# Twelve row slots, zero products at stage openings, and an earlier expert choice in the last two attention steps

## The chip, the cores and the metric

The kernel runs on one core of one Trainium2 chip. The metric is the device time of one execution in microseconds (us). Engines are named as in the profile: PE is TensorE (matmuls), PEld its weight loads, DVE VectorE, ACT ScalarE, POOL GpSimd, SP the engine that here only issues DMAs. PE's clock has two levels, 1.2 and 2.4 GHz, which the profile shows as a granted clock of 0.50 and 1.00.

## What is computed

2048 tokens of width 128 go through three residual blocks (a macaron block):

```
x = x + 0.5 * ffn(layernorm(x))          # mixture of experts
x = x + attention(layernorm(x))          # linear attention
x = x + 0.5 * ffn(layernorm(x))          # the same experts again
ffn(x):       logits = x @ Wr + br; p = softmax(logits); e = argmax(p)
              out = (gelu(x @ W1[e] + b1[e]) @ W2[e] + b2[e]) * max(p)      # 8 experts, hidden 512
attention(x): q, k, v, g = x @ Wq.T, x @ Wk.T, x @ Wv.T, x @ Wg.T           # 8 heads of 16
              q, k = rope(q), rope(k)
              o = (q.(k^T v) * s + sum v) / (q.(sum k) * s + S) + conv5(v) + b
              out = (o * g) @ Wo.T
```

A sequence of attention has 256 tokens, so there are 8 of them.

## The kernel before, in words

**Experts.** Each token needs one expert only. Tokens are sorted by expert into tiles of 128 rows; 23 tiles (`NT`) are always enough. `experts(f)` runs the 23 tiles, for f = 0 ahead of attention and f = 1 behind it. A tile n passes `turn(n)` (PE transposes the rows, L1171), `turned_high` (ACT, L463) and `turned_low` (DVE, L865: the low half of a split of the rows into two f16 numbers), `hidden(n)` (PE, twelve f16 products, L1183 to L1185), `gelu` (ACT, L469), `project(n)` (PE, four f32 products that count as eight, L1196), `y_out` (ACT). For f = 1 DVE then adds the rows back (`add_rows`, L881) and POOL scatters the tile to the output (L424). PE goes turn(i + 3), hidden(i + 2), project(i), for each i; turns, hidden parts and projections of the first tiles come in the order turn 0, hidden 0, turn 1, turn 2, hidden 1.

**Slots and queues.** The rows of a tile lie in one of `RX` = 8 slots of `ringX`. For f = 0 POOL fills them by gathers (L392). For f = 1 SP does by plain DMAs (`load_rows`, L320), after it has read the tile's first row from a table (`value_load`, L318). The slot of tile n is free once tile n - 8 is placed in the output, since the scatter reads the tile's destinations, and `add_rows` its rows, from the slot. SP waits for that in `wait_slot_x`. Expert weights lie in a ring of 6; SP loads some, DVE copies the others (`copy_weights`, L874 and L875, each behind a register load that shows as "issue"); in the second stage DVE copies for all of the ten middle tiles.

**Placing for the second stage.** Tokens are chosen and placed in three groups, `GROUPS1`: 8, 4 and 4 blocks of 128 tokens, as attention finishes them. A group needs: its sums (`stats`, `deviations`, `scales`), its transposed rows (`raw_of_step`, `raw_copy`), logits (`logits_of_group`, L1134), the choice (`choose`: seven small DVE operations), `probability` (ACT, an exponential with its own function table), `weigh`, `ranks` (PE), `place1` (DVE, ends in `pos1`), `payload` (ACT writes normalized rows). Then POOL scatters one block after another to `rows1` (L418). SP may load the first five tiles (`EARLY`) of the second stage when the first two groups are scattered, and the next ones when the third is and DVE has written `rowtab` again.

**Attention.** Four steps a = 0 to 3 of two sequences each. PE: `norm_attention` (transposes), `means`, `keys`, `values_by_rows`, `queries`, `conv` (five taps), `keys_values`, `gates`, `denominators`, `turn_reciprocals`, `numerators`, `output`. DVE: `add_ffn` (adds the experts' output, read back by 16 POOL gathers, L399), `rope_k`, `rope_q`, `mask_kv`, `invert`, `scale_q`, `gate_mix`, `add_attention`. Steps are pipelined: in the loop a, PE makes queries and keys of step a + 1 beside numerators and output of a. Every engine's order is written out by hand, and each waits on semaphores.

**Zero products.** `keep_busy(count)` multiplies zeros into a bank that nobody reads, to keep PE occupied (L1124).

## Time and profile before

| | us |
|---|---|
| median of 3 runs (213.26 to 215.24) | 214.81 |
| the profiled execution | 213.58 |
| its span, first to last instruction | 211.8 |
| PE busy | 179.2 (85%) |
| DVE busy | 128.4 (61%) |
| ACT busy | 107.2 (51%) |
| POOL busy | 90.3 (43%) |
| mean granted clock | 0.921 |

All times below count from the start of the span. The stages, read off the trace: preparation and first choice to 29 us, experts(0) 29 to 76, attention 77 to 140, the last choice and the opening of experts(1) to 162, experts(1) on to 202, and the last scatters. Shares of busy time are means over stages with different limits, so each term must be read in its own stage. In the timeline an entry has its start, its duration, the engine, the source line, what it writes from what, and in brackets the idle time of that engine just before, with what ended it.

### The profile page before, as it was taken

To read this page: it belongs to the slowest core of one execution; us is meant where nothing else is said; L and a number is where in the kernel's file an instruction comes from. 1 tells how busy PE (TensorE), PEld (TensorE's weight loads), DVE (VectorE), ACT (ScalarE), POOL (GpSimd) and SP (SyncE) were. 2 spreads that over 40 slices of the span, in tenths; PEclk is the share of its full clock that TensorE was granted. 3 is DMA by queue.
4 is the path that set the end of the run, shared out by engine and by line. 5 is a ranking of instruction groups with operands and counts; after the bars stand their busy time and mean duration, and the time that the engine had idled before them with its cause. 6 is when DMAs were issued, how large, how long until landed. Compare 5 with 4: busy or idle time off the path is not lost.

```text
span 211.8 us, 4808 instructions
## 1 busy us (share of the span) xinstructions
PE 179.2 (85%) x1569; PEld 145.3 (69%) x1569; DVE 128.4 (61%) x481; ACT 107.2 (51%) x260; POOL 90.3 (43%) x129
## 2 busy tenths in 40 slices
PE   7999958999999957998999896965879998898910
PEld 3754428999999946566768693733369988898900
DVE  0979945334242668487999959898676765233210
ACT  3567654455556764112442476476444655565510
POOL 6083077777612756700000001775522656354550
PEclk9999995899999995899999999996767999999995
DMA  6999734477764541269999100112621132221000
GB/s 171 364 394 364 280 136 150 152 208 266 172 255 169 157 111 37 52 215 387 379 378 376 36 0 0 51 53 96 218 55 49 47 85 75 57 54 41 16 22 0
DMA packets 22284, 32.46 MB, mean 153 GB/s; under 512 B 2650, under 2 KB 13022, under 8 KB 22260
## 3 DMA queue, kind: packets, MB, share of 16 engines
q1 hardware_dynamic: 16080, 25.25, 33.7%
q0 software_dynamic: 2496, 4.70, 8.7%
q10 hardware_dynamic: 3684, 2.21, 3.7%
q8 instruction: 13, 0.21, 0.4%
q14 instruction: 11, 0.09, 0.1%
HBM read 11.38 MB, written 14.41 MB: 122 GB/s over the span
## 4 chain that ended last, share of the span: by engine, by line
PE 46%; DVE 19%; DMA 17%; issue 6%; POOL 5%; ACT 2%; SPq 1%; POOLq 1%; ACTq 0%
PE bank L1196 12%; DMA ringX<-rows 5%; DMA out<-ybuf,ringX 5%; POOL w1f L399 3%; DMA x<-x_in 3%; PE bank L1184 3%; PE bank L1183 3%; PE bank L1185 3%; PE bank L1171 2%; PE bank L1124 2%; PE bank L1261 2%; PE bank L1262 2%; PE bank L1263 2%; PE bank L1134 2%; DVE inrow L757 2%
## 5 line engine op out<-in xcount | busy, mean ns | idle before, releaser
L1196 PE MATMUL bank<-ring,act 128*128 128x128 f32 x304 | 43.9, 290 | 0.0
L1196 PEld LDWEIGHTS bank<-ring,act 128*128 128x128 f32 x304 | 38.7, 200 | 0.0
L418 POOL DMA_INDIRECT rows<-pay,pos x16 | 15.5, 971 | 49.6 <-DVE pos L782 45.5
L424 POOL DMA_INDIRECT out<-ybuf,ringX x23 | 24.9, 1083 | 25.3 <-DVE ybuf L881 19.9
L469 ACT ACTIVATE act<-bank 128x512 f32<-128x512 f32 x46 | 27.5, 598 | 12.0 <-PE bank L1185 10.0
L865 DVE TENSOR_TENSOR xl<-bank,xh 128x128 f16<-128x128 f32 x46 | 13.3, 289 | 32.5 <-ACT xh L463 32.2
L1183 PE MATMUL bank<-xh,ring 128*128 128x128 f16 x152 | 30.1, 232 | 1.7 <-DVE xl L865 1.6
L392 POOL DMA_INDIRECT ringX<-rows,idx x23 | 23.0, 1000 | 17.2 <-DVE idx L766 9.1
L1184 PE MATMUL bank<-xl,ring 128*128 128x128 f16 x152 | 30.1, 232 | 0.0
L1185 PE MATMUL bank<-xh,ring 128*128 128x128 f16 x152 | 30.1, 232 | 0.0
L463 ACT CAST xh<-bank 128x128 f16<-128x128 f32 x46 | 12.2, 265 | 30.0 <-PE bank L1171 30.0
L399 POOL DMA_INDIRECT w1f<-sorted_y,pos x16 | 15.6, 978 | 15.0 <-DMA sorted_y<-ybuf 10.7
L874 DVE COPY ring<-table 128x1024 f16 x25 | 11.0, 438 | 15.5 <-issue 14.5
L1171 PE MATMUL bank<-cf,ringX 128*128 128x128 f32 x46 | 13.8, 299 | 6.8 <-DMA ringX<-rows 4.2
L1183 PEld LDWEIGHTS bank<-xh,ring 128*128 128x128 f16 x152 | 15.8, 104 | 2.3 <-issue 1.2
L1184 PEld LDWEIGHTS bank<-xl,ring 128*128 128x128 f16 x152 | 15.9, 105 | 0.6
L1185 PEld LDWEIGHTS bank<-xh,ring 128*128 128x128 f16 x152 | 15.9, 105 | 0.0
L1124 PE MATMUL bank<-warm 128*128 128x512 f16 x43 | 14.6, 479 | 1.3 <-POOL eps L361 1.3
L672 DVE BATCH_NORM_STATS2 bn<-x 128x6 f32<-128x128 f32 x48 | 10.2, 278 | 5.3 <-DMA x<-x_in 5.0
L1171 PEld LDWEIGHTS bank<-cf,ringX 128*128 128x128 f32 x46 | 6.8, 149 | 9.4 <-DMA ringX<-rows 5.2
L491 ACT ACTIVATE ybuf<-bank,ringX 128x128 f32<-128x128 f32 x23 | 10.6, 462 | 1.9 <-PE bank L1196 1.9
L881 DVE SCALAR_TENSOR_TENSOR ybuf<-ringX,ybuf 128x128 f32<-128x128 f32 x23 | 8.1, 352 | 5.0 <-ACT ybuf L491 3.8
(232 smaller groups left out, 415.7 us busy)
## 6 DMA issues: line engine op xcount, KB each, us to landing
rows<-padrow SPq DMA_DIRECT2D x4, 2128.0 KB, 15.9
ring<-table SPq DMA_DIRECT2D x13, 512.0 KB, 3.1
w1f<-w_in SPq DMA_DIRECT2D x4, 512.0 KB, 8.4
table<-w_in SPq DMA_DIRECT2D x4, 512.0 KB, 11.7
ringX<-rows SPq DMA_DIRECT2D x23, 66.5 KB, 1.9
sorted_y<-ybuf ACTq DMA_DIRECT2D x7, 192.0 KB, 3.3
x<-x_in SPq DMA_DIRECT2D x4, 256.0 KB, 5.5
rows<-xn SPq DMA_DIRECT2D x4, 256.0 KB, 5.3
```

Source lines behind the costliest of these rows:

```text
L392: nc.gpsimd.indirect_dma_start(out=ringX[:, n % RX, 1:D + 1], out_offset=None, in_=rows0, in_offset=bass.IndirectOffsetOnAxis(ap=idx[:, n: ...
L399: nc.gpsimd.indirect_dma_start(out=yback[:, t, :], out_offset=None, in_=sorted_y[0:tiles * P, :], in_offset=bass.IndirectOffsetOnAxis(ap=p ...
L418: nc.gpsimd.indirect_dma_start(out=rows1, out_offset=bass.IndirectOffsetOnAxis(ap=pos1[:, t:t + 1], axis=0), in_=pay[:, t, :], in_offset=N ...
L424: nc.gpsimd.indirect_dma_start(out=out, out_offset=bass.IndirectOffsetOnAxis(ap=ringX[:, n % RX, IDX:IDX + 1].bitcast(U32), axis=0), in_=y ...
L469: nc.scalar.activation(act[:, n % RING, :], bank[n % RING][:], ACT.Gelu, scale=1.0 / WSCALE).then_inc(gelu_ready, 1)
L865: nc.vector.tensor_tensor(xl[:, n % RING, :], bank[6 + n % 2][:, 0:P], xh[:, n % RING, :], ALU.subtract).then_inc(xl_ready, 1)
L1124: nc.tensor.matmul(bank[4][:], warm[:, 0:P], warm[:], start=True, stop=True)
L1171: nc.tensor.transpose(bank[6 + n % 2][:, 0:P], ringX[:, n % RX, 1:D + 1], ident).then_inc(tile_turned, 1)
L1183: nc.tensor.matmul(o, hi, xh[:, r, :], start=True, stop=False)
L1184: nc.tensor.matmul(o, hi, xl[:, r, :], start=False, stop=False)
L1185: last = nc.tensor.matmul(o, lo, xh[:, r, :], start=False, stop=True)
L1196: last = nc.tensor.matmul(o, act[:, n % RING, c * P:(c + 1) * P], weights_of(n)[1][:, c * P:(c + 1) * P], start=False, stop=(c == HC - 1))
```

## The change

Six edits. (1) `RX` goes from 8 to 12. (2) PE: zero products are added. 12 instead of 8 stand ahead of the first experts; three stand between turn and hidden of a stage's first tile, and for f = 0 four more behind that; 4, 4 and 3 around `norm_attention(0)` and `means(0)`. (3) PE: project(0) of a stage goes ahead of turn 3 and hidden 2. (4) Attention's opening: DVE's `low_attention(0)` no longer stands behind the arrival of blocks 6 and 7 and the sums of the second step, and ACT's `means(0)` goes ahead of `deviations`. (5) The last two attention steps are re-ordered on DVE, PE and ACT: the first group's choose, weigh and place1 go ahead of `rope_q(3)` and `gate_mix(2)`, the first two raw transposes move forward, logits go ahead of values_by_rows, the second group's sums ahead of `invert(3)`, `payload` is cut in halves, and an exponential's table is loaded ahead of its use. POOL waits for half a payload only. (6) SP reads two row numbers ahead of each wait for scatters, and loads one of the two weight sets of the early tiles later, between row loads.

```
-RING, RW, RX, RY = 3, 6, 8, 6
+RING, RW, RX, RY = 3, 6, 12, 6
 # SP
             sp.wait_ge(tables_ready, 2)
-            for i in range(EARLY):
-                load_weights(NT + i)
+            ahead = [row_of(NT + i) for i in range(2)]
+            load_weights(NT + 1)
             for g, count in enumerate((8, 4)):
                 sp.wait_ge(scattered[g], 16 * count)
-            for i in range(EARLY):
+            for i in range(2):
+                load_rows(NT + i, ahead[i])
+            for i in range(2, EARLY):
+                load_weights(NT + i)
                 load_rows(NT + i)
             sp.wait_ge(tables_ready, 3)
+            ahead = [row_of(NT + EARLY + i) for i in range(2)]
             sp.wait_ge(scattered[2], 16 * 4)
 # ACT
             experts(0, first_norms)
             norm_attention(0)
+            means(0)
             deviations(U_ATT + 1)
-            means(0)
...
             spread(2)
             raw_copy(4, 0, 5)
+            means(3)
             deviations(U_F1)
             raw_copy(5, 1, 5)
+            nc.scalar.activation(spare[:, 3:4], eps[:], ACT.Exp)
+            payload(0, 0, 4)
             values(3)
-            nc.scalar.activation(spare[:, 3:4], eps[:], ACT.Exp)
-            payload(0)
             probability(1, 0, 8, ld1)
+            payload(0, 4, 8)
+            nc.scalar.activation(spare[:, 4:5], eps[:], ACT.Sqrt)
             gates(3)
-            nc.scalar.activation(spare[:, 4:5], eps[:], ACT.Sqrt)
-            spread(3)
             raw_copy(6, 2, 5)
             deviations(U_F1 + 1)
-            payload(1)
+            spread(3)
+            nc.scalar.activation(spare[:, 8:9], eps[:], ACT.Exp)
             probability(2, 8, 4, ld1)
+            payload(1, 8, 12)
 # DVE, opening of attention
-            arrive(1)
+            add_ffn(4, 6)
             low_attention(0)
+            add_ffn(6, 8)
+            stats(U_ATT + 1)
             norm_attention(1)
 # DVE, behind the loop over a = 0, 1 (the loop's own order is kept)
+            scales(U_F1, 2)
+            scale_q(2)
+            choose(1, *GROUPS1[0], 2, ld1, hot1[0])
+            weigh(1, *GROUPS1[0], pay[:, 0:8, COEF])
+            place1(0)
+            gate_mix(2)
+            rope_q(3)
+            add_attention(2)
+            mask_kv(3)
+            v.wait_ge(x_updated, 3)
+            stats(U_F1 + 1)
+            invert(3)
             scales(U_F1 + 1, 2)
             choose(2, *GROUPS1[1], 2, ld1, hot1[1])
+            scale_q(3)
+            weigh(2, *GROUPS1[1], pay[:, 8:12, COEF])
+            place1(1)
             gate_mix(3)
-            place1(1)
-            weigh(2, *GROUPS1[1], pay[:, 8:12, COEF])
             add_attention(3)
 # PE, experts
                 turn(n0)
+                keep_busy(3)
                 hidden(n0)
+                if f == 0:
+                    keep_busy(4)
                 turn(n0 + 1)
                 turn(n0 + 2)
                 hidden(n0 + 1)
+                project(n0)
                 for i in range(NT):
...
-                    project(n0 + i)
+                    if i:
+                        project(n0 + i)
 # PE, ahead of and behind experts(0)
-            keep_busy(8)
+            keep_busy(12)
...
             experts(0)
+            keep_busy(4, 2)
             norm_attention(0)
+            keep_busy(4, 2)
             means(0)
+            keep_busy(3, 2)
 # PE, step 2 (raw_of_step(0) now stands ahead of means(3), raw_of_step(1) behind keys(3))
+            turn_reciprocals(2)
+            logits_of_group(0)
+            values_by_rows(3)
+            numerators(2)
+            conv(3, 0)
+            ranks(1, GROUPS1[0][1], hot1[0])
+            keys_values(3)
+            conv(3, 1, 2)
+            output(2)
+            conv(3, 3)
+            gates(3)
+            conv(3, 4)
             raw_of_step(2)
+            denominators(3)
+            logits_of_group(1)
             turn_reciprocals(3)
-            logits_of_group(1)
+            ranks(2, GROUPS1[1][1], hot1[1])
             numerators(3)
-            ranks(2, GROUPS1[1][1], hot1[1])
             output(3)
```

## Rows read from the trace of the kernel before

**Rows 1.** The page's line of PE's granted clock, 40 slices, in tenths.

```profile
PEclk9999995899999995899999999996767999999995
```

**Rows 2.** The chain that ended last, experts(1): start, duration, what.

```profile
164.56 3.60 DMA out<-ybuf,ringX
...
168.32 1.76 DMA ringX<-rows
```

**Rows 3.** Waits of SP's queue: total us, times, longest.

```profile
SPq L320 <- DMA out<-ybuf,ringX: 13.3, 8, 3.5
```

**Rows 4.** Timeline of DVE in experts(1): the low half of each tile.

```profile
163.04 0.29 DVE L865 TENSOR_TENSOR xl<-bank,xh 128x128 f16<-128x128 f32 x1 [0.49 <-ACT xh L463]
...
164.84 0.28 DVE L865 TENSOR_TENSOR xl<-bank,xh 128x128 f16<-128x128 f32 x1
...
168.41 0.28 DVE L865 TENSOR_TENSOR xl<-bank,xh 128x128 f16<-128x128 f32 x1
...
170.78 0.29 DVE L865 TENSOR_TENSOR xl<-bank,xh 128x128 f16<-128x128 f32 x1 [0.52 <-ACT xh L463]
...
177.92 0.28 DVE L865 TENSOR_TENSOR xl<-bank,xh 128x128 f16<-128x128 f32 x1
...
181.54 0.29 DVE L865 TENSOR_TENSOR xl<-bank,xh 128x128 f16<-128x128 f32 x1 [2.91 <-ACT xh L463]
...
192.22 0.29 DVE L865 TENSOR_TENSOR xl<-bank,xh 128x128 f16<-128x128 f32 x1 [1.07 <-ACT xh L463]
...
194.99 0.29 DVE L865 TENSOR_TENSOR xl<-bank,xh 128x128 f16<-128x128 f32 x1 [2.05 <-ACT xh L463]
```

**Rows 5.** PE in windows: from:to, length, busy (count), granted clock, DMA share, GB/s.

```profile
31.90:38.50 6.60, 5.90 (x43) 0.50 0.37 126
79.80:86.30 6.50, 5.04 (x31) 0.50 0.16 40
154.80:161.50 6.70, 5.60 (x43) 0.50 0.21 55
```

**Rows 6.** Timelines of PE and DVE at attention's opening.

```profile
79.05 0.35 DVE L915 SCALAR_TENSOR_TENSOR x<-w1f,coef,x 128x128 f32<-128x128 f32 x1 [0.79 <-DMA w1f<-sorted_y,pos]
...
82.92 0.69 DVE L935 TENSOR_TENSOR t<-bank,cf 128x512 f32<-128x512 f32 x1 [0.54 <-PE bank L1255]
...
88.52 1.28 DVE L935 TENSOR_TENSOR t<-bank,cf 128x512 f32<-128x512 f32 x2
...
81.35 0.29 PE L1253 MATMUL bank<-wah,xah 128*128 128x128 f16 x1 [1.46 <-DVE xal L972]
```

**Rows 7.** Waits of DVE from 117 to 141 us: total, times, longest.

```profile
DVE lt L699 <- PE bank L1134: 1.7, 1, 1.7
DVE qn L1004 <- PE bank L1339: 0.8, 2, 0.5
DVE den L997 <- PE bank L1332: 0.3, 1, 0.3
DVE x L1019 <- PE bank L1355: 0.2, 1, 0.2
```

**Rows 8.** Timelines of POOL, DVE and PE between attention and experts(1).

```profile
131.43 1.00 POOL L418 DMA_INDIRECT rows<-pay,pos  x1 [41.61 <-DVE pos L782]
...
145.56 0.96 POOL L418 DMA_INDIRECT rows<-pay,pos  x1 [0.30 <-issue]
...
140.88 0.68 DVE L1019 TENSOR_TENSOR x<-bank,x 128x512 f32<-128x512 f32 x1
...
147.71 3.59 PE L1124 MATMUL bank<-warm 128*128 128x512 f16 x8
```

**Rows 9.** Timeline of ACT: the exponential's table for the second group.

```profile
138.47 1.28 ACT L449 ACT_TABLE_LOAD   x1
```

**Rows 10.** All of one line's instructions: duration in ns min/median/max, first to last start.

```profile
L874 DVE COPY ring<-table x25: 426/427/554, 28.9 to 177.2; 128x1024 f16 x25
L424 POOL DMA_INDIRECT out<-ybuf,ringX x23: 980/982/1240, 162.2 to 204.1; - x23
```

More of the change, by code:

```diff
@@ L353, in _ @@
                     sp.wait_ge(fixed_ready, 1)
-                load_rows(NT + i)
+                load_rows(NT + i, ahead[i - EARLY] if i < EARLY + 2 else None)
             for s in range(RY):
@@ L910, in other_tiles, with add_ffn @@
                     add_rows(NT - 1)
-            def add_ffn(t0):
-                for t in range(t0, t0 + 4):
+            def add_ffn(t0, t1):
+                for t in range(t0, t1):
                     v.wait_ge(back_done[t], 16)
@@ L1061, in _ @@
             invert(0)
-            for a in range(3):
+            for a in range(2):
                 if a == 0:
                     arrive(2)
-                elif a == 1:
+                else:
                     norm_attention(3)
-                else:
-                    scales(U_F1, 2)
                 scale_q(a)
-                if a == 2:
-                    choose(1, *GROUPS1[0], 2, ld1, hot1[0])
                 rope_q(a + 1)
@@ L1074, in _ @@
                     norm_attention(2)
-                elif a == 2:
-                    weigh(1, *GROUPS1[0], pay[:, 0:8, COEF])
-                    place1(0)
                 gate_mix(a)
                 mask_kv(a + 1)
-                if a < 2:
-                    low_attention(a + 2)
+                low_attention(a + 2)
                 add_attention(a)
@@ L1120, in _, with keep_busy @@
         def _(pe):
-            def keep_busy(count):
+            def keep_busy(count, b=4):
                 for _ in range(count):
-                    nc.tensor.matmul(bank[4][:], warm[:, 0:P], warm[:], start=True, stop=True)
+                    nc.tensor.matmul(bank[b][:], warm[:, 0:P], warm[:], start=True, stop=True)
             def raw_turn(k, t0, b):
@@ L1415, in _ @@
             for a in range(3):
-                if a == 2:
-                    raw_of_step(1)
                 queries(a + 1)
-                if a == 2:
-                    turn_reciprocals(a)
-                values_by_rows(a + 1)
-                if a == 2:
-                    logits_of_group(0)
-                    conv(a + 1, 0)
-                else:
+                if a < 2:
+                    values_by_rows(a + 1)
                     conv(a + 1, 0)
@@ L1428, in _ @@
                     conv(a + 1, 1, 2)
-                numerators(a)
-                keys_values(a + 1)
-                if a == 2:
-                    ranks(1, GROUPS1[0][1], hot1[0])
-                    conv(a + 1, 1, 2)
-                if a == 1:
-                    norm_attention(3)
-                conv(a + 1, 3)
-                if a == 0:
-                    norm_attention(2)
-                gates(a + 1)
-                output(a)
-                denominators(a + 1)
-                if a < 2:
+                    numerators(a)
+                    keys_values(a + 1)
+                    if a == 1:
+                        norm_attention(3)
+                    conv(a + 1, 3)
+                    if a == 0:
+                        norm_attention(2)
+                    gates(a + 1)
+                    output(a)
+                    denominators(a + 1)
+                    if a == 1:
+                        raw_of_step(0)
                     means(a + 2)
-                conv(a + 1, 4)
-                if a < 2:
+                    conv(a + 1, 4)
                     keys(a + 2)
-                if a == 1:
-                    raw_of_step(0)
+                    if a == 1:
+                        raw_of_step(1)
+            turn_reciprocals(2)
[10 more added lines that the diff above has]
+            conv(3, 4)
             raw_of_step(2)
+            denominators(3)
+            logits_of_group(1)
             turn_reciprocals(3)
-            logits_of_group(1)
+            ranks(2, GROUPS1[1][1], hot1[1])
             numerators(3)
-            ranks(2, GROUPS1[1][1], hot1[1])
             output(3)
```

30 lines of the change are left out of this document (16 added, 14 removed).

## The prediction, made before the changed kernel ran

> **What bounds the kernel now.** I read PE's granted clock in the page first, then the chain of waits, then the timelines of the engine that each stage waits for. The page's clock line shows four dips, each about one slice and a half long [rows 1]. In windows fitted to three of them PE is granted 0.50, its lower level, while it is 78% to 89% busy: real work at half rate [rows 5]. The fourth, 145 to 151 us, holds mainly eight zero products, 3.59 us long [rows 8]. Ahead of each dip PE had been waiting in pieces at a stage's opening.
>
> In experts(1) the chain leaves PE and runs through DMAs: the scatter of a finished tile takes 3.60 us, and a row load behind it 1.76 us [rows 2]. SP waited for scatters 8 times, 13.3 us in total [rows 3]. How much of that reaches the end is read from the low halves, which DVE makes once per tile. Undisturbed they are 1.80 us apart; three times they are 2.37, 3.62 and 2.77 us apart [rows 4]. These are tiles 9, 14 and 21.
>
> Between 117 and 141 us DVE is the engine with the least idle time, 3.0 us in five waits [rows 7]; its order decides when the last attention result is added to x at 140.88 us [rows 8], and from there a chain of small DVE operations leads to the first low half of experts(1).
>
> **The change, part by part**, against the profiled execution (213.58 us, span 211.8).
>
> *1. Twelve slots.* With 8, the slot for tile i + 8 must be placed, loaded and turned within four tile times behind project(i), 4 x 1.8 = 7.2 us. In the chain's first loop, scatter and load ran from 164.56 to 170.08 [rows 2], and the same chain has 1.7 us of ACT, DVE and queue ahead of the scatter: 7.2 us, so it just fails, and longer loops fail by more. With 12 there are eight tile times, 14.4 us, against at most about 10 us in the second loop. All three gaps close: (2.37 - 1.80) + (3.62 - 1.80) + (2.77 - 1.80) = **-3.4** [rows 4]. At least 0, if something else is late by as much at the same tiles; nothing more than 3.4 is there. I take -3.4. The next thing in line is a ybuf slot, six tiles or 10.8 us behind: the loop to "placed" is about 5.3 us, so it holds. In the first ten tiles DVE, with a copy of weights per tile, runs at the same 1.80 us as PE, so it can't catch up on a late start, but doesn't add to it either.
>
> *2. Opening of experts(0).* In the dip PE was busy 5.90 us at half rate [rows 5]; at full rate that is 2.95 us. The zero products (twelve ahead, three and four between the first tile's parts) fill nearly all of the waits for the first gathers, so I expect no fall. Four of them stand ahead of turn 1 and delay the second tile by some 0.2 us, and PE then waits for DVE and gathers for another 0.3. **-2.4**; bounds 0 (the clock falls all the same) and -2.95. Project 0 moved ahead costs nothing: its bias, weights and gelu are ready while PE waits for rows of tile 3. The read-back gathers and stores behind it follow PE, so this gain passes on to attention.
>
> *3. Opening of attention.* Before, keys(0) began at 81.35 us, released by the low half, which stood behind the adding of block 7 at 79.05 and the sums [rows 6]. Without these DVE can do it as soon as ACT has copied, so PE starts at about 80.3, behind three zero products. At full rate its 5.04 busy us [rows 5] need 2.5. Then DVE binds: the sums of step 1 now come behind the low half, so the normalized blocks are 0.6 us later, and `rope_k(0)`, which began at 82.92, stays there; 2.0 us of it and the next low half, 0.6, bring `rope_q(0)` to 85.5 instead of 88.52 [rows 6]. **-3.0**; bounds -1.0 (clock falls, only the earlier start stays) and -3.6 (both in full).
>
> *4. The last two attention steps.* The work of DVE between 117 us and the last add is the same, so the gain is in idle time. The wait of 1.7 us for the first group's logits shrinks to about 0.6: the wait of PE between two raw transposes goes, and logits stand ahead of values_by_rows. The other waits, 1.3 us, mostly go, since outputs and denominators are asked for later. New: gate_mix(3) no longer has place1 and weigh behind it, so DVE stands about 1.2 us for the last output product, and about 0.3 elsewhere. 3.0 - 2.1 = **-0.9** for the add at 140.88 [rows 7, 8]. Bounds: -3.0 with no idle time left, +1.2 if the old waits stay and the new one is added. ACT's table load, 1.28 us [rows 9], moves behind spread(3) and ends just ahead of the second choice; it is covered by choose and scale_q(3). The Trainium skill (ScalarE: Activation LUTs, Rules for kernel authors) budgets about 2.7 us for each switch of sets. By that the second exponential would come 1.4 us later and this part would end at about +0.3; the row has less than half of that duration.
>
> POOL's first scatter is released about 3.5 us earlier (131.43 to about 128), since 1.9 us of rope and 1.7 us of waiting leave its path. The twelve scatters, 1.27 us each, then end at about 144 instead of 146.5 [rows 8]. That frees SP early, but the first low half needs DVE, whose chain is only 0.9 us earlier, so the other 1.6 us lie beside it. SP's two read-ahead row numbers and the weight load moved past a row load shorten the second tile's wait by 1 us; the weights of the fourth tile land some 4 us ahead of use.
>
> *5. Opening of experts(1).* DVE waited 0.49 us for tile 5 [rows 4], which goes, and about 0.2 of a wait for tile 1: **-0.7**, at most -1.2. PE waits for DVE several times here, and I expect one more dip of the clock, as before. While it lasts DVE sets the pace for three tiles and PE at half rate for perhaps one: **+0.5**, bounds 0 and +2.5 (the dip lies wholly in tiles that PE needs; half of 5.60 busy us [rows 5] is 2.8). The eight zero products behind the last ranks end by 150.4 even at half rate, ahead of need.
>
> Sum: -3.4 - 2.4 - 3.0 - 0.9 - 0.7 + 0.5 = -9.9, so 203.7 for an execution like the profiled one. The median of the runs shown is 1.2 us above that; if the dips fall differently from run to run, fewer of them also mean less of this, so I add half: **204.3 us**.
>
> **The rivals.**
>
> *A. The clock falls all the same in one or both of the first two openings.* For: PE still waits there, and the dip at 154.8 came after a stretch in which it was busy for about two thirds. Against: with the added products less than a fifth of either stretch is idle. Price +2.4 and +2.0; one of them gives 206.5, both 208.7. Chance 0.17.
>
> *B. The tail of attention gives nothing and the dip in experts(1) costs its full price.* For: this is the part with the most moved waits, worked out to tenths. Price 0.9 + 2.0: 207.2. Chance 0.14.
>
> *C. The slots are not what held the tiles* (the slot wait is replaced at once by SP's queue or by POOL's). For: scatters already take 3.6 to 4 us and POOL is one queue. Against: SP's waits in this stretch name the scatters and nothing else [rows 3], and POOL idles in each tile time. Price +3.4: 207.7. Chance 0.05.
>
> *D. Copies of weights held by scatters.* For the first ten tiles DVE has no slack, so every hold would lengthen a tile; at a whole scatter, 0.98 us, ten copies cost 9.8 us and the time would be 214.1, no change. Against: 25 copies took 426 to 554 ns, median 427, while scatters stretched from 0.98 to 1.24 us [rows 10]; POOL gives way, and it has the room. The Trainium skill (SBUF — State Buffer, Who interferes with whom) says that of a VectorE copy in a two-port mode and a GpSimd operation the one that starts second is blocked for the whole of the other. Chance 0.01.
>
> *E. Slower.* One mechanism: PE's clock, in experts(1). Zero products and project 0 shift where PE waits; if PE then never earns the full level back in the stretch in which DVE paces it, every tile takes about 3.4 us instead of 1.8. A dip twice as long as seen costs 3 us more; slower than before it gets from about seven tiles at half rate beyond the forecast (7 x 1.6 = 11 us): 215.5. Nothing in the clock line shows a dip longer than 7 us while PE has work [rows 1, 5]. Chance 0.02.
>
> That leaves 0.61 for the forecast.
>
> **How the numbers follow.** The forecast's own bounds (parts 2 to 5 off by a few tenths each, the median anywhere between +0 and +1.2) give 202.0 to 206.0. To hold 8 in 10 the range takes in rivals B and C, and A but for its end: **201.5 to 208.3**. About 1% (2.1 us) can be told from no change: faster 0.97, within 1% 0.02, slower 0.01 to 0.02; I write 0.96, 0.02 and 0.02.
>
> **What would show it.** Clock line: dips at 32 and 80 us gone; one may stay between 135 and 160. SP's queue: no wait for scatters that a turn sees; low halves of experts(1) 1.8 us apart from tile 4 to 22. First scatter about 9 us earlier than 131.4 by the span (3.5 + 5.4), the last attention add at about 134.6. A first low half of experts(1) at about 145.8; if it comes later, part 4 is wrong. A mean clock below 0.92 would make parts 2 and 3 wrong.

## The result, and the profile after

The changed kernel took 204.97 us in the median of four runs (204.68 to 205.9), the kernel before, run beside it, 215.03 (213.26 to 217.02). The ratio is 0.9566 (95% interval 0.9497 to 0.9635): 4.3% faster. The execution profiled below took 204.85 us. Medians here and below are of all runs, while ratios leave out those more than 1.5% above the fastest of their kernel.

The page of the changed kernel: its span, PE's granted clock in 40 slices, and the shares of the chain that ended last.

```profile
span 203.0 us, 4859 instructions
...
PEclk9999999999999999999999999855599999999975
...
PE 61%; DVE 17%; DMA 7%; issue 5%; POOL 3%; ACT 2%; POOLq 1%; ACTq 0%
```

Against [rows 1] the dips at 32 and 80 us are gone, and so are the two between 144 and 162. In their place stands one, from 130 to 147 us, that begins six us *ahead* of the last attention add. I laid the two profiled executions over each other by events that both have, and so read the 8.8 us by stage:

| stretch | before, us | after, us | difference | predicted |
|---|---|---|---|---|
| start to the first gather | 26.60 | 26.07 | -0.5 | 0 |
| first gather to the 13th low half of experts(0) | 26.34 | 24.08 | -2.3 | -2.4 |
| to the start of `rope_q(0)` | 35.58 | 33.37 | -2.2 | -3.0 |
| to the first attention add | 15.57 | 15.58 | 0.0 | 0 |
| first to last attention add (the tail of attention) | 36.79 | 37.53 | +0.7 | -0.9 |
| to the first low half of experts(1) | 11.22 | 11.43 | +0.2 | 0 |
| first to fifth low half | 8.68 | 8.81 | +0.1 | about -0.2, with the next row's first tiles |
| fifth low half to the last scatter | 43.33 | 38.51 | -4.8 | -3.4 |
| last scatter to the end | 7.69 | 7.62 | -0.1 | 0 |

The first row is the arrival of the input and no part of the change: in the changed kernel run again the same stretch was 27.34 us.

PE in windows of the changed kernel. Columns: from:to, length, busy time of PE, PEld, DVE, ACT and POOL with their counts, granted clock, DMA share, GB/s. The first two windows are the openings of experts(0) and of attention, the third is the new dip.

```profile
30.00:37.00 7.00, 6.23 (x74) 5.41 (x75) 3.69 (x10) 3.38 (x9) 5.24 (x6) 1.00 0.60 214
74.00:81.00 7.00, 5.94 (x50) 3.67 (x48) 4.86 (x22) 3.42 (x13) 3.26 (x5) 1.00 0.27 70
130.30:147.50 17.20, 14.25 (x46) 7.86 (x47) 11.97 (x64) 9.18 (x21) 7.34 (x9) 0.50 0.21 68
```

Where 43 and 31 pieces ran at 0.50 [rows 5], now 74 and 50 run at 1.00. The third window is 17 us at 0.50, the lower level, 1.2 GHz.

What SP still waits for in the ring of rows (total us, times, longest), and the low halves of experts(1) on DVE:

```profile
SPq L324 <- DMA out<-ybuf,ringX: 5.0, 6, 1.5
```

```profile
156.87 0.29 DVE L877 TENSOR_TENSOR xl<-bank,xh 128x128 f16<-128x128 f32 x1
...
158.00 0.28 DVE L877 TENSOR_TENSOR xl<-bank,xh 128x128 f16<-128x128 f32 x1
...
159.53 0.29 DVE L877 TENSOR_TENSOR xl<-bank,xh 128x128 f16<-128x128 f32 x1
...
161.33 0.28 DVE L877 TENSOR_TENSOR xl<-bank,xh 128x128 f16<-128x128 f32 x1
...
173.78 0.29 DVE L877 TENSOR_TENSOR xl<-bank,xh 128x128 f16<-128x128 f32 x1 [1.06 <-ACT xh L472]
```

SP still waits 5.0 us for scatters (13.3 in [rows 3]), but no turn does: from the seventh low half (159.53) to the last (188.04) all stand 1.76 to 1.80 us apart, and the gaps of 2.37, 3.62 and 2.77 us of [rows 4] are gone. Two gaps are *shorter* than the steady one: 1.13 and 1.53 us, behind the fifth and sixth low half. Before, these two were 2.26 and 1.80.

The tail of attention: numerators(3), output(3), the DVE operation between them and the last add.

```profile
131.06 2.08 PE L1368 MATMUL bank<-qn,kvm 128*128 128x256 f32 x4 [0.32 <-DVE qn L1016]
...
133.59 0.88 DVE L1024 SCALAR_TENSOR_TENSOR att<-bank,vbias,gate 128x256 f32<-128x256 f32 x2 [0.63 <-DVE run L795]
...
134.52 2.07 PE L1377 MATMUL bank<-wattn,att 128*128 128x128 f32 x8 [1.39 <-DVE att L1024]
...
136.63 0.69 DVE L1031 TENSOR_TENSOR x<-bank,x 128x512 f32<-128x512 f32 x1 [2.17 <-PE bank L1377]
```

The two groups of products take 2.08 and 2.07 us, and DVE stands 2.17 us ahead of the add. Ahead of L1024 it stands 0.63 us; the profile names DVE's own L795 there, but that had ended at 132.96, and what ended last was the numerators, at 133.14. The waits of DVE from 112 to 136.7 us (total, times, longest), to be read beside [rows 7], whose sum is 3.0:

```profile
DVE x L1031 <- PE bank L1377: 2.2, 1, 2.2
DVE lt L711 <- PE bank L1151: 0.6, 1, 0.6
DVE att L1024 <- DVE run L795: 0.6, 1, 0.6
```

The first scatter of a placed block starts at 123.06 us, where it was 131.43 [rows 8].

### The profile page after: what moved, and what is told of

The parts are those of the page before. It is cut to its first block, busy times and chain, and to the rows that moved or that the text cites. A ratio compares the mean times of both kernels' runs of the same rounds, so it can differ in the third digit from the quotient of the medians.

```text
span 203.0 us, 4859 instructions
## 1 busy us (share of the span) xinstructions
PE 179.4 (88%) x1594; PEld 142.5 (70%) x1594; DVE 128.9 (64%) x481; ACT 107.2 (53%) x261; POOL 89.9 (44%) x129
## 4 chain that ended last, share of the span: by engine, by line
PE 61%; DVE 17%; DMA 7%; issue 5%; POOL 3%; ACT 2%; POOLq 1%; ACTq 0%
PE bank L1213 18%; PE bank L1200 5%; PE bank L1201 4%; PE bank L1202 4%; PE bank L1141 4%; PE bank L1151 3%; PE bank L1188 2%; PE bank L1368 2%; PE bank L1283 2%; PE bank L1285 2%; PE bank L1284 2%; DMA x<-x_in 2%; DMA sorted_y<-ybuf 2%; PE bank L1377 2%; DMA ringX<-rows,idx 2%
## 5 line engine op out<-in xcount | busy, mean ns | idle before, releaser
L1213 PE MATMUL bank<-ring,act 128*128 128x128 f32 x304 | 42.1, 282 | 0.0
L1213 PEld LDWEIGHTS bank<-ring,act 128*128 128x128 f32 x304 | 36.9, 192 | 0.0
L1200 PE MATMUL bank<-xh,ring 128*128 128x128 f16 x152 | 27.4, 219 | 3.3 <-issue 3.0
L877 DVE TENSOR_TENSOR xl<-bank,xh 128x128 f16<-128x128 f32 x46 | 13.3, 288 | 25.5 <-ACT xh L472 24.1
L1202 PE MATMUL bank<-xh,ring 128*128 128x128 f16 x152 | 27.4, 219 | 0.0
L1201 PE MATMUL bank<-xl,ring 128*128 128x128 f16 x152 | 27.4, 219 | 0.0
L1141 PE MATMUL bank<-warm 128*128 128x512 f16 x68 | 22.0, 459 | 1.3 <-POOL eps L369 1.3
L886 DVE COPY ring<-table 128x1024 f16 x25 | 12.0, 482 | 15.1 <-issue 13.9
L1200 PEld LDWEIGHTS bank<-xh,ring 128*128 128x128 f16 x152 | 14.8, 98 | 5.3 <-issue 4.6
L1201 PEld LDWEIGHTS bank<-xl,ring 128*128 128x128 f16 x152 | 14.8, 98 | 0.3
L1202 PEld LDWEIGHTS bank<-xh,ring 128*128 128x128 f16 x152 | 14.9, 98 | 0.0
L1188 PE MATMUL bank<-cf,ringX 128*128 128x128 f32 x46 | 12.7, 280 | 1.3 <-DMA ringX<-rows,idx 1.3
L1141 PEld LDWEIGHTS bank<-warm 128*128 128x128 f16 x68 | 7.7, 118 | 8.2 <-issue 3.8
```

The costliest lines, as they stand in the source:

```text
L877: nc.vector.tensor_tensor(xl[:, n % RING, :], bank[6 + n % 2][:, 0:P], xh[:, n % RING, :], ALU.subtract).then_inc(xl_ready, 1)
L1141: nc.tensor.matmul(bank[b][:], warm[:, 0:P], warm[:], start=True, stop=True)
L1188: nc.tensor.transpose(bank[6 + n % 2][:, 0:P], ringX[:, n % RX, 1:D + 1], ident).then_inc(tile_turned, 1)
L1200: nc.tensor.matmul(o, hi, xh[:, r, :], start=True, stop=False)
L1201: nc.tensor.matmul(o, hi, xl[:, r, :], start=False, stop=False)
L1202: last = nc.tensor.matmul(o, lo, xh[:, r, :], start=False, stop=True)
```

## The experiments

**My theory**: slots, zero products and the dip of the clock in the tail account for the whole difference; the changes of order by themselves for next to nothing. The rivals: the openings gained by the moved instructions (project(0), the low half ahead of the arrival of blocks 6 and 7); the tail lost by its new order, not by the clock; or the earlier scatters carried a gain that something else ate. In the stage figures below each profiled execution is measured between the same events as in the table above. Three sets of kernels ran on three chips, each with the kernel before: medians 213.99 (13 runs), 214.8 (7) and 215.35 us (7). The profiled execution is one of a kernel's runs and in several cases the slowest of them (212.41 us beside a median of 208.8 in the first below), so effects are read from stages and not from its total.

**Slots.** First the changed kernel with the old number:

```
-RING, RW, RX, RY = 3, 6, 12, 6
+RING, RW, RX, RY = 3, 6, 8, 6
```

> The changed kernel with 8 row slots again, all else as changed. Theory (slots hold three tiles of experts(1)): low halves again have three gaps well over 1.8 us, the queue of SP names the scatters, and the time is 204.97 + 3.4 = 208.4 us (207.9 to 209.2). Rival (the other edits took the pressure off the slots): 205.0 to 205.8. Rival (an earlier opening makes the slots bind harder): 209.5 or more.

Measured: 208.8 us (206.07 to 212.41; ratio to before 0.9715, 0.954 to 0.9889). From the fifth low half to the last scatter it took 43.10 us, 4.6 more than with twelve. SP's waits and the low halves:

```profile
SPq L324 <- DMA out<-ybuf,ringX: 11.9, 8, 4.3
```

```profile
164.30 0.28 DVE L877 TENSOR_TENSOR xl<-bank,xh 128x128 f16<-128x128 f32 x1
...
167.26 0.29 DVE L877 TENSOR_TENSOR xl<-bank,xh 128x128 f16<-128x128 f32 x1 [1.09 <-ACT xh L472]
...
174.41 0.28 DVE L877 TENSOR_TENSOR xl<-bank,xh 128x128 f16<-128x128 f32 x1
...
177.91 0.29 DVE L877 TENSOR_TENSOR xl<-bank,xh 128x128 f16<-128x128 f32 x1 [1.64 <-ACT xh L472]
...
185.03 0.29 DVE L877 TENSOR_TENSOR xl<-bank,xh 128x128 f16<-128x128 f32 x1 [1.07 <-ACT xh L472]
...
188.48 0.29 DVE L877 TENSOR_TENSOR xl<-bank,xh 128x128 f16<-128x128 f32 x1 [2.73 <-ACT xh L472]
```

The gaps are back, 2.96, 3.50 and 3.45 us; over 1.78 that is (1.18 + 1.72 + 1.67) = 4.6 us, the whole difference of the stretch. They are longer than in the kernel before; the tiles ahead of them now come sooner, which would explain it, but no run separates that.

Then the kernel before with twelve, and nothing else:

```
-RING, RW, RX, RY = 3, 6, 8, 6
+RING, RW, RX, RY = 3, 6, 12, 6
```

> The kernel before with 12 row slots and nothing else. Theory: the three gaps go, 3.4 us less than before: 211.6 us against 215.0. If slots only pay together with the earlier opening, less than 1 us.

Measured: 212.55 us (209.59 to 213.54, ten runs) beside 213.99 (208.73 to 217.23, thirteen). The ratio of 1.0044 (0.9945 to 1.0143) settles nothing, as runs of the kernel before reach from 208.73 to 217.23, and the 211.6 us expected were missed. The stretch itself is clear: 39.60 us instead of 43.33, -3.7. The total of the profiled execution (212.88) gained only 0.7, because in it the clock fell in other places too:

```profile
PEclk9978997999999995999999999655785999999995
```

The dip in slices 29 to 31 began at 133.2 us, and from the first to the last attention add it took 39.85 us instead of 36.79. So a falling clock in the tail needs none of the change's new order, nor its zero products. The part of the slots is settled: about 3.7 us alone, 4.6 within the changed kernel.

**Zero products.** The changed kernel without those that were added:

```
-                keep_busy(3)                 # between turn and hidden
-                if f == 0:
-                    keep_busy(4)
...
-            keep_busy(12)
+            keep_busy(8)
...
-            keep_busy(4, 2)                  # around norm_attention(0), means(0)
-            keep_busy(4, 2)
-            keep_busy(3, 2)
```

> The changed kernel without any of the added zero products (the twelve ahead of the first experts are eight again, the 3 and 4 within a stage's opening and the 4, 4, 3 at attention's opening are gone). Theory (they hold the clock): both first dips are back, each at granted clock 0.50 for some 6.7 us; +2.1 for the first and +1.4 to +2.4 for the second: 208.5 to 209.5 us. Rival (the orders of project 0 and of the low half fill the openings by themselves): no dip, 204.8 to 205.3. A third dip in experts(1)'s opening would add up to 1 us to either.

Measured: 208.03 us (206.25 to 209.68; 0.9734, 0.9609 to 0.9859), a little under the 208.5 to 209.5 expected. Clock line, and the windows of its dips:

```profile
PEclk9999995899999996799999999856699999999995
```

```profile
31.50:38.20 6.70, 5.82 (x43) 5.64 (x44) 2.74 (x9) 2.01 (x6) 5.11 (x6) 0.50 0.49 169
79.40:86.20 6.80, 6.15 (x36) 4.80 (x37) 5.36 (x19) 2.71 (x10) 3.99 (x5) 0.50 0.17 46
```

And the reverse, the kernel before with the same zero products and nothing else (the lines above with the signs turned):

> The kernel before with the added zero products alone (12 for 8 ahead of the first experts, 3 in both openings, 4 more for f = 0, and 4, 4, 3 at attention's opening). Theory (these alone hold the clock in the first two openings, and the orders add little): no dip near 32 and 80 us; the twelfth low half of experts(0) comes 24.1 us behind the first gather instead of 26.3, attention's first add another 1.5 to 2.2 us nearer; 214.8 - 4.2 = 210.6 us. Rival (project 0 and the low half's place are needed with them): dips stay or less than 2 us of gain, 213 us.

Measured: 209.92 us (207.36 to 211.56; 0.9676, 0.9564 to 0.9788).

```profile
PEclk9999999999999999999999997558599999999995
```

```profile
31.50:38.20 6.70, 6.18 (x69) 5.12 (x67) 3.55 (x10) 3.30 (x9) 5.18 (x6) 1.00 0.49 169
79.40:86.20 6.80, 6.44 (x54) 4.52 (x55) 5.54 (x13) 2.78 (x10) 5.17 (x6) 1.00 0.20 51
```

The four kernels make a square. From the first gather to the first attention add they take, with neither 77.49 us (before), with the zero products alone 73.24, with the moved instructions alone 77.82, with both 73.03. In this square the zero products carry the whole gain of both openings, 4.25 and 4.79 us; the moved instructions alone made it 0.3 us longer, within what single profiles differ by. How much they differ the other kernels show: the one before with twelve slots, also without the zero products, took 75.98 us for the same stretch, with a first dip of 4 us instead of 7; the eleven executions with them took 72.58 to 74.48. So the size is good to a microsecond or two, the direction holds in each of them. Which of the added products are needed was not tried. The total of this profiled execution (211.56 us, the slowest of its four) shows only 2.0 us, since a dip from 128.9 us made the tail 40.06 instead of 36.79.

The Trainium skill (TensorE: Matmul & The Clock Gate, What's actually happening) puts the penalty of the ramp up to full clock at under 1% of a typical kernel's span. Two falls in the middle of this kernel cost 4.25 us of 213.58, 2.0%; for them the measurement decides.

**Moved instructions at the openings, one at a time.** Project(0) put back behind turn 3 and hidden 2:

```
                 hidden(n0 + 1)
-                project(n0)
...
-                    if i:
-                        project(n0 + i)
+                    project(n0 + i)
```

> The changed kernel with project(0) of both stages behind turn 3 and hidden 2 again. The prediction gave this edit nothing of its own. Theory: hidden work of DVE sets the pace of both openings, so the time from the first low half of a stage to the fifth changes by less than 0.3 us and the total by less than 0.5 us, 204.5 to 205.5. Rival (it fills PE's wait for the fourth tile's rows in both stages): 1 us per stage more, up to 207 us, and a dip of the clock in experts(1)'s opening.

Measured: 206.48 us (205.34 to 207.06, five runs; 0.9646, 0.9578 to 0.9713). No stage of experts(1) moved: first to fifth low half 8.77 us (8.81 in the changed kernel), from there to the last scatter 38.51 (38.51). In experts(0), first gather to 13th low half, it took 24.47 us, where the other kernels with the zero products took 23.87 to 24.29. But the profiled execution was the fastest of the five (205.34; the others 206.43 to 207.06), so it can't show where those lost their time. The median lies above the 204.5 to 205.5 expected, 0.8 above that of the changed kernel run again on another chip, and about 1 above two other variants on the same chip (205.41 and 205.5, below). Up to 1 us for project(0) stays open.

Attention's opening with DVE's and ACT's old order:

```
-            means(0)                         # ACT
             deviations(U_ATT + 1)
+            means(0)
...
-            add_ffn(4, 6)                    # DVE
+            arrive(1)
             low_attention(0)
-            add_ffn(6, 8)
-            stats(U_ATT + 1)
```

> The changed kernel with low_attention(0) behind the arrival of blocks 6 and 7 and the second step's sums again, and ACT's deviations ahead of means(0). The prediction has keys(0) 1.05 us earlier by this edit, of which DVE's later sums eat 0.6. Theory: rope_q(0) moves by less than 0.5 us against the changed kernel and the total by as little, 204.7 to 205.5. Rival (without the edit PE stands idle long enough for the clock to fall at attention's opening): 207 us.

Measured: 205.2 us (204.81 to 207.26; 0.9562, 0.947 to 0.9654). From the 13th low half to `rope_q(0)` it took 33.33 us, in the changed kernel 33.37, and in that one run again 34.25. But most of this stretch lies ahead of the edit, where rows are stored and read back. Counted from the sums of the first step (the first `BATCH_NORM_STATS2` of attention, 71.24 us here and 72.34 in the changed kernel) `rope_q(0)` came 12.16 us later with the old order, 11.73 in the kernel before with zero products, and 11.17 to 11.92 in the nine executions with both edits, five of them at 11.17 or 11.18. So the edit is worth something between nothing and 1.0 us, which the arrival of the rows hid in this pair.

**The tail.** The changed kernel with the old order of its last two attention steps, payload whole again (the block in the diff from `scales(U_F1, 2)` on, ACT's and PE's part of it):

```
-            choose(1, *GROUPS1[0], 2, ld1, hot1[0])
-            weigh(1, *GROUPS1[0], pay[:, 0:8, COEF])
-            place1(0)
             gate_mix(2)
             rope_q(3)
+            # choose, weigh and place1 as in the kernel before
```

> The changed kernel with the last two attention steps in the order of before (edit 5 undone on DVE, PE, ACT; all other edits kept). In the changed kernel's profile the last attention add came 0.75 us later than part 4 of the prediction starts from, because a long dip of the clock lay on numerators(3) and output(3). Theory (the order is worth 1.1 us, the dip took 1.85 of it): the old order is 0.5 to 0.8 us faster than the changed kernel, 204.3 us. Rival (the order pays as predicted, through the scatters and the opening of experts(1)): 205.9 or more. If the dip moves too, anything between.

Measured: 205.59 us (204.9 to 206.26; 0.9637, 0.9538 to 0.9736). The theory's 204.3 us were missed as was the rival's 205.9, so the median separates neither. The tail took 37.09 us, with a short dip from 135.1 to 139 us. Behind the first attention add the first scatter started 27.34 us, as in the kernel before, against 23.96 in the changed kernel: 3.4 us later, and yet it was 11.32 us from the last add to the first low half, against 11.43. Earlier scatters did not bring the first tile forward. The first to fifth low half took 9.60 us instead of 8.81, but a second dip, from 145 to 152.5 us, lay on these tiles; with the new tail and such a dip up to 151 us (the old opening, above) they took 9.29.

Zero products in the last attention step, to keep the clock:

```
             raw_of_step(2)
+            keep_busy(1, 2)
             denominators(3)
             logits_of_group(1)
+            keep_busy(2, 2)
             turn_reciprocals(3)
+            keep_busy(2, 2)
             ranks(2, GROUPS1[1][1], hot1[1])
+            keep_busy(1, 2)
             numerators(3)
+            keep_busy(6, 2)
             output(3)
```

> The changed kernel with twelve more zero products in the last attention step: 1 ahead of denominators(3), 2 ahead of turn_reciprocals(3), 2 ahead of ranks, 1 ahead of numerators(3), 6 ahead of output(3). Theory (the dip that begins near 130 us slows numerators(3) and output(3) by 1.85 us together): the dip doesn't begin before output(3) is done, the last attention add comes 35.7 us behind the first one instead of 37.5, and the kernel takes 1.8 us less, 203.2 us. Rival 1 (the clock falls all the same, or the zero products stand in the way): 204.8 to 205.8. Rival 2 (the end of attention is hidden by scatters and row loads): the add is earlier and the first low half of experts(1) is not, 205.0 us.

Measured: 205.41 us (203.16 to 205.95; 0.9546, 0.9461 to 0.9631).

```profile
PEclk9999999999999999999999999998597999999975
```

```profile
141.80:149.00 7.20, 5.71 (x23) 2.27 (x24) 5.30 (x28) 3.52 (x8) 2.61 (x3) 0.53 0.41 134
155.50:159.00 3.50, 3.50 (x27) 3.44 (x25) 2.45 (x9) 1.22 (x3) 0.84 (x1) 0.52 0.30 78
```

The tail took 36.18 us, 1.35 less. But the dip had only moved: one part went behind the last add, and one to 155.5 us, where tiles are under way. There, from the fifth low half to the last scatter, it cost 39.68 - 38.51 = 1.2 us. Nearly all of the gain was spent again, and the 203.2 us expected were missed. One of the four runs, not profiled, took 203.16 us at a mean clock of 0.978 (0.956 to 0.970 in the others).

`early_tiles` (the table by which SP finds its rows) ahead of the last attention add:

```
             gate_mix(3)
+            early_tiles()
             add_attention(3)
...
-            early_tiles()
```

> The changed kernel with DVE's early_tiles, 3.0 us of small operations that need only the second group's place, moved ahead of the last attention add, where DVE stood idle for 2.2 us. Theory (the chain of DVE from the last add to the first low half sets the start of experts(1)): that distance falls from 11.4 to 8.4 us, the add comes 0.9 us later, and the kernel takes 2.1 us less, 202.9 us. Rival (rows, weights or the eighth scatter behind bind next): the distance falls by less than 1 us, 204.5 us or more.

Measured: 205.5 us (204.94 to 206.15; 0.9576, 0.9508 to 0.9645). The last add came 0.7 us later behind the first one, and from it to the first low half it took 10.28 us, 1.15 less. Of the rest a new wait took its share, that of DVE for the last group's logits. First DVE's wait from 130 to 152 us (total, times, longest), then where it stands and what PE did ahead of it:

```profile
DVE lt L711 <- PE bank L1151: 1.2, 1, 1.2
```

```profile
142.02 1.06 PE L1151 MATMUL bank<-wrc,xrT 128*128 128x8 f32 x8 [0.16 <-ACT xrT L454]
...
143.11 0.19 DVE L711 TENSOR_TENSOR lt<-bank,rstd 128x32 f32<-128x32 f32 x1 [1.21 <-PE bank L1151]
```

DVE's backlog was only part of this chain; taken away, transposes, copies and logits are as late. Net -0.5 us in the profile, nothing in the median; expected were 3.0 us less in this distance and 202.9 us.

Both edits together:

> Both together: the twelve zero products in the last attention step, and early_tiles ahead of the last add. With the clock held DVE is idle for only about 1.2 us there, so the add comes 1.8 us later than with the zero products alone and the chain behind it is 3.0 us shorter: 1.2 us less than with them alone, 202.0 us. If either has no effect alone, only the other's.

Measured: 206.77 us (204.48 to 207.84; 0.9568, 0.9476 to 0.966). The profiled execution had its clock low from 140 to 150.5 and from 157.3 to 161 us (39.67 us from fifth low half to last scatter), and once between 13.9 and 17.5, so that the first gather started at 28.3. The add came 1.8 us later than with the zero products alone, as expected, but the chain behind it was 0.7 us shorter and not 3.0, and the 202.0 us expected were missed by far. In this execution, with its dips, the two gains don't add.

**No dip until the last scatters.** The twelve zero products of the last attention step again, and more behind them: 5, 5, 12 and 14 in place of 3, 2, 2 and 8 around the last group's transposes, logits and ranks, and at the opening of experts(1):

```
                 turn(n0 + 2)
+                if f == 1:
+                    keep_busy(3)
                 hidden(n0 + 1)
                 project(n0)
+                if f == 1:
+                    keep_busy(2)
...
                         hidden(n0 + i + 2)
+                    if f == 1 and i == 0:
+                        keep_busy(4)
```

> The twelve zero products of the run a_fill, and more behind them, since there the dip only moved to 142 and 155 us: 5 instead of 3 ahead of raw 3, 5 instead of 2 ahead of the last logits, 12 instead of 2 ahead of the last ranks, 14 instead of 8 ahead of experts(1), and in its opening 3 ahead of hidden 1, 2 behind project 0, 4 ahead of project 1. Theory (a dip costs only where PE has work): no dip between 130 and 165 us, last add 36.2 us behind the first as in a_fill, the stretch from the fifth low half of experts(1) to the last scatter 38.5 us instead of 39.7: 203.4 us. Rival (the zero products push real work back, being in the same queue): last low halves later by 1 us or more, 205.0 or more.

Beside it the changed kernel once more, without any edit:

> The changed kernel once more, beside the other three: its spread from run to run is what their medians are held against. 204.7 to 206.5 us; a long dip from about 130 us to beyond the last attention add again, since every kernel so far with the new order and without zero products in the last step had one.

Measured: 203.54 us (202.91 to 204.58; 0.9455, 0.9371 to 0.9539) against 205.7 (205.24 to 206.81; 0.9547, 0.947 to 0.9624). On the same chip, no run of the one is as slow as the fastest of the other: 2.2 us, and faster than both kernels of this case. By the stages of the two profiled executions 1.35 us of that is the tail; another 1.3 lies ahead of the first gather and 0.3 from there to the first attention add, where the two kernels don't differ. So 1.35 us is what is shown for the edit.

```profile
PEclk9999999999999999999999999999999999999985
```

```profile
131.39 1.13 PE L1374 MATMUL bank<-qn,kvm 128*128 128x256 f32 x4
...
133.50 0.88 DVE L1024 SCALAR_TENSOR_TENSOR att<-bank,vbias,gate 128x256 f32<-128x256 f32 x2 [0.18 <-DVE run L795]
...
134.43 1.16 PE L1383 MATMUL bank<-wattn,att 128*128 128x128 f32 x8 [0.61 <-DVE att L1024]
...
135.63 0.69 DVE L1031 TENSOR_TENSOR x<-bank,x 128x512 f32<-128x512 f32 x1 [1.25 <-PE bank L1383]
```

The clock line falls only at its end, from 195.5 us on; near its end it falls in every run here. The same products as in the changed kernel's tail now take 1.13 and 1.16 us instead of 2.08 and 2.07, DVE stands 0.18 and 1.25 us behind them instead of 0.63 and 2.17, and the tail takes 36.19 us instead of 37.53. DVE still stands 1.25 us ahead of the last add: that is the wait that the new order makes, without the clock's part in it, and about what the prediction gave for it (1.2). From the fifth low half on it is 38.50 us, so here the added products cost nothing.

## Why the prediction was right, and where it was not

The forecast was the likeliest case's, 204.3 us; measured 204.97. The sum of its parts was -9.9 and the profiled executions differ by 8.7, of which 0.5 is the arrival of the input: 8.3 against 9.9. Two of its five parts were off by over a microsecond, in opposite directions. That the total came within 0.7 us is in part luck: part 5 made good most of what part 4 had lost, and the 1.6 us missing from the sum shrank by the 0.5 of the input's arrival and by the 0.6 added to get from a profiled execution to the median, where only 0.1 was needed.

*Part 1, twelve slots: right in mechanism and place.* Read from three gaps, -3.4; the single edit gave -3.7. Within the changed kernel the slots are worth 4.6. Rival C is out. SP's remaining 5.0 us of waits show that it is the gaps between low halves that count, not SP's total.

*Part 2, opening of experts(0): right*, -2.3 for -2.4; the square puts all of it down to the zero products. Project(0) moved ahead was costed at nothing; its stages show nothing clear, and its median leaves up to 1 us open.

*Part 3, opening of attention: mechanism right, -3.0 forecast, -2.2 came.* The terms of the sum held. From the first step's sums to keys(0) it took 6.10 us instead of 7.18, 1.08 sooner where 1.05 were forecast, and to `rope_q(0)` 11.18 instead of 14.35, -3.2. First the kernel before, then the changed one; their keys(0) and `rope_q(0)` stand at 81.35 and 88.52 [rows 6], and at 78.44 and 83.52 us:

```profile
74.17 0.87 DVE L672 BATCH_NORM_STATS2 bn<-x 128x6 f32<-128x128 f32 x4
```

```profile
72.34 0.87 DVE L684 BATCH_NORM_STATS2 bn<-x 128x6 f32<-128x128 f32 x4
...
78.44 0.22 PE L1275 MATMUL bank<-wah,xah 128*128 128x128 f16 x1
...
83.52 1.28 DVE L947 TENSOR_TENSOR t<-bank,cf 128x512 f32<-128x512 f32 x2
```

What failed is the step "this gain passes on to attention": ahead of these sums, from the 13th low half on, the changed kernel took 22.19 us and the kernel before 21.23, 1.0 more. In the chains of both the store of sorted rows that the first read-back gather waits for accounts for it, with 3.17 us to land before and 4.16 now:

```profile
63.79 3.17 DMA sorted_y<-ybuf
```

```profile
61.14 4.16 DMA sorted_y<-ybuf
```

In the changed kernel run again the store took 4.66 us, and in the one with the old opening, which is the same kernel up to this store, 3.17. So the edits by themselves don't explain it, and what does stays open.

*Part 4, the tail: wrong.* I expected -0.9 and the last add at 134.6 us; it was +0.7, at 136.63. The failed step is the sum of waits: I priced every PE operation of the tail at full clock, and looked for a dip behind the last add only. Instead the clock fell at 130.3 us, and numerators(3) and output(3) took 0.95 and 0.9 us longer. DVE waits for either: 0.45 us of the first and 0.92 of the second reached it, 1.4 together, against the 1.34 by which the tail is longer than without a dip. So the wait for the last output product, priced at 1.2, was 2.2, and the other new wait, priced at 0.3, was 0.6; the wait for the first group's logits shrank to 0.6 as forecast, and all waits were 3.4 us, where the forecast left 2.1 of 3.0. With the clock held by zero products the new order took 36.19 us against 36.79, -0.6: near the forecast. In the six executions of the new order without other edits to it and with a dip that began 5.7 to 7.7 us ahead of the last add the tail was 37.2 to 37.6 us; in the two of the old order with a dip 10.8 and 11.2 us ahead of it, 39.85 and 40.06. So a dip costs the tail more the sooner it begins; how much of that difference is the order's isn't separated. The first scatter, 123.06, came where I put it (about 122.5), 3.4 us earlier within attention than before (3.5 forecast), and that it lies beside the path of the first tile is shown by the kernel with the old tail.

*Part 5, opening of experts(1): better than forecast by about 1 us.* I took +0.5 for a dip and -0.7 for waits. In the changed kernel no dip reached this stretch, and the two short gaps gave 2.26 - 1.13 and 1.80 - 1.53, together 1.4 us; 3.4 of the slots and this 1.4 make the 4.8 of the table. The 0.2 us at tile 1 did not come, nor anything of the 1 us that SP's early row numbers and the moved weight load (edit 6) were to take off the second tile's wait: the first two low halves are 1.72 us apart and were 1.73. Edit 6 was not tried alone. What I wrote of DVE, that with a copy per tile it runs at 1.80 us and "can't catch up on a late start", is refuted. Two copies of weights show why:

```profile
157.33 0.42 DVE L886 COPY ring<-table 128x1024 f16 x1
...
160.65 0.43 DVE L886 COPY ring<-table 128x1024 f16 x1 [0.40 <-issue]
```

I read them so: where DVE is behind, the register load ahead of the copy is done in the meantime and the copy starts at once; only where DVE has caught up does its idle time "issue" show. With gaps of 1.13 and 1.53 us shown, the 1.80 us can't be DVE's own need. A dip at that place takes the catching up away again: +1.2 in the kernel with zero products in the last attention step, +1.1 in the kernel before with twelve slots (a dip from 157 to 164).

*The table load.* It stands at 129.22 us, and the exponential behind it ended at 130.84, ahead of its first use by DVE at 130.92, which had not waited:

```profile
128.59 0.62 ACT L553 COPY rspread<-rden 128x512 f32<-128x512 f32 x1 [0.30 <-DVE rden L1011]
129.22 1.28 ACT L656 ACT_TABLE_LOAD   x1
130.52 0.20 ACT L656 ACTIVATE spare<-eps 128x1 f32<-128x1 f32 x1
```

The Trainium skill (ScalarE: Activation LUTs, Rules for kernel authors) budgets 2.7 us for a switch of sets; from the end of the copy to the start of the next operation it is 1.3 us here, so the measurement decides. The sentence on it in part 4 ends at +0.3, where -0.9 and 1.4 us later make +0.5.

*The rivals.* A, C and D did not happen (the 25 copies of L886 took 0.48 us in the mean). B named the tail as the weak part and was half right: it gave nothing, but the dip did not reach experts(1). E rested on "nothing longer than 7 us": the new dip lasts 17 us, so E would have needed a higher chance, though the dip ended ahead of the tiles that pay for it.

*Of the signs given ahead*, the dips at 32 and 80, the low halves 1.8 apart, the first scatter and the mean clock (0.939) came as said; the last add and the first low half (148.06 for 145.8) did not, and as the prediction had it, that meant part 4.

Left open: why a dip falls where it does. The changed kernel had it from 130.3 to 147.5 us in one execution and from 131.6 to 142 and 145.2 to 149 in another.

## What to carry to other kernels

Price each engine operation of a stretch at both clocks that the trace shows, and treat a dip as something that can move: filling one opening with zero products may send the fall to the next place with waits, so fill them all, or see that the place where it lands lies off the path. For a ring of slots, compare the loop of one slot (write, wait, reload) with the number of slots times the pace, and remember that the price of too few slots can grow with other gains (3.7 us alone, 4.6 within the changed kernel). A gap ahead of the critical event is only worth what stands next in its chain: scatters 3.4 us earlier and row numbers read ahead brought nothing here that a stage shows. And measure a stage from the event nearest ahead of the edit; from one further off, the arrival of data can hide a microsecond.

## What I had not expected of the hardware

*A copy of DVE that waited for a whole POOL operation.* In rival D copies met scatters and lost at most 0.13 us each [rows 10]. Against a computing operation of POOL it is different. Timelines of POOL and DVE, changed kernel:

```profile
56.15 1.55 POOL L404 TENSOR_TENSOR convw<-taps,wattn 128x640 f32<-128x640 f32 x1
...
56.58 1.41 DVE L886 COPY ring<-table 128x1024 f16 x1 [0.65 <-issue]
...
57.91 0.41 DVE L887 COPY ring<-table 128x512 f32 x1
```

The copy, 0.43 us elsewhere, took 1.41 and ended 0.3 us behind POOL's operation. With the changed kernel run again it took 1.30 us behind the same POOL operation at 56.95, and 1.28 with eight slots, so the slots are not the cause. In the kernel before, POOL's operation ran from 57.66 to 59.20 and no copy began well inside it: whether the two meet is a matter of tenths of a microsecond. This is what the Trainium skill (SBUF — State Buffer, Who interferes with whom) says of a VectorE copy in a two-port mode: it is blocked for the whole of a GpSimd operation that has begun, and the trace agrees. Here it cost the path nothing, as later tiles caught up.

*A dip in the preparation.* In some executions the clock also fell between 13.5 and 17.5 us; the first gather then started at 28.1 to 28.3 us instead of 26.0 to 27.3. It was seen in kernels with and without each part of the change, and explains part of the spread between runs of one kernel.
